# Compressed-interaction network on one core: four pair tiles of layer one in three rounded terms, squares by ScalarE, the last product in two column tiles

**Profiler page.** The page is one execution under the profiler, slowest core; times in us unless marked ns, Lnnn a source line. Parts: engine busy times, 40 slices in busy tenths (PEclk is TensorE's granted clock), DMA queues, the critical chain, the costliest instruction groups (busy, mean ns, idle before and its releaser), DMA issues.

```text
span 1202.1 us, 20288 instructions
## 1 busy us (share of the span) xinstructions
PE 1177.0 (98%) x5041; PEld 922.7 (77%) x5041; DVE 1053.0 (88%) x3169; ACT 783.4 (65%) x2601; POOL 944.5 (79%) x967
## 2 busy tenths in 40 slices
PE   5999999999999999999999999999999999999997
PEld 4677878777777778777777777787777777777787
DVE  5899999999998399999999998399999999999284
ACT  4477777767676277777676776277676677777173
POOL 5588888888887288888888888288888898888274
PEclk9999999999999999999999999999999999999999
DMA  7532252333322222222233221222222332221000
GB/s 209 174 107 70 79 174 73 90 92 98 98 87 54 62 72 87 83 78 88 91 97 97 93 72 49 87 64 79 89 79 90 95 98 95 70 73 60 12 6 3
DMA packets 97825, 101.50 MB, mean 84 GB/s; under 512 B 42980, under 2 KB 56900, under 8 KB 97580
## 3 DMA queue, kind: packets, MB, share of 16 engines
q1 hardware_dynamic: 96556, 99.15, 27.3%
q10 hardware_dynamic: 1152, 1.06, 0.3%
HBM read 93.88 MB, written 1.05 MB: 79 GB/s over the span
## 4 chain that ended last, share of the span: by engine, by line
PE 93%; DVE 5%; issue 1%; DMA 1%; ACT 1%; SPq 0%; DVEq 0%; ACTq 0%
PE p L718 23%; PE p L720 23%; PE p L719 23%; PE o_p L690 9%; PE p L747 5%; DVE acc L599 3%; PE g_p L732 1%; PE g_p L733 1%; PE g_p L734 1%; DVE z L564 1%; PE o_p L682 1%; PE o_p L684 1%; PE o_p L683 1%; PE p L774 1%; DMA gs<-w 1%
## 5 line engine op out<-in xcount | busy, mean ns | idle before, releaser
L599 DVE SCALAR_TENSOR_TENSOR acc<-p,xn,acc 128x128 f32<-128x128 f32 x2564 | 701.7, 338 | 91.8 <-PE p L720 89.2
L450 ACT ACTIVATE tm<-p,xn 128x128 f32<-128x128 f32 x2044 | 581.9, 368 | 206.8 <-PE p L720 205.8
L718 PE MATMUL p<-w1h,o0h 128*128 128x512 f32 (+1 forms) x1280 | 558.5, 436 | 6.9 <-DVE o0l L571 2.0
L720 PE MATMUL p<-w1h,o0l 128*128 128x512 f32 (+1 forms) x1280 | 499.3, 390 | 0.0
L719 PE MATMUL p<-w1l,o0h 128*128 128x512 f32 (+1 forms) x1280 | 498.8, 390 | 0.0
L381 POOL TENSOR_TENSOR su<-su,tm 128x512 f32<-128x512 f32 x255 | 352.6, 1383 | 86.7 <-issue 32.7
L718 PEld LDWEIGHTS p<-w1h,o0h 128*128 128x128 f32 x1280 | 241.6, 189 | 86.8 <-DVE acc L599 36.0
L719 PEld LDWEIGHTS p<-w1l,o0h 128*128 128x128 f32 x1280 | 241.8, 189 | 69.4 <-issue 29.9
L720 PEld LDWEIGHTS p<-w1h,o0l 128*128 128x128 f32 x1280 | 241.3, 189 | 51.5
L369 POOL TENSOR_TENSOR su<-tm 128x512 f32<-128x512 f32 x128 | 173.8, 1358 | 86.7 <-ACT tm L450 81.8
L564 DVE TENSOR_TENSOR z<-xs,xa 128x512 f32<-128x512 f32 (+2 forms) x204 | 209.1, 1029 | 0.6 <-DMA gs<-xr 0.4
(11 more groups left out here) (53 smaller groups left out, 727.9 us busy)
## 6 DMA issues: line engine op xcount, KB each, us to landing
xs<-xp SPq DMA_DIRECT2D x187, 256.0 KB, 3.5
xa<-xq SPq DMA_DIRECT2D x93, 256.0 KB, 2.7
xb<-xr SPq DMA_DIRECT2D x31, 304.0 KB
xd<-xe SPq DMA_DIRECT2D x256, 20.0 KB, 2.0
w2s<-w SPq DMA_DIRECT2D x1, 2496.0 KB, 9.3
xn<-xt SPq DMA_DIRECT2D x31, 78.0 KB, 1.8
gs<-w SPq DMA_DIRECT2D x9, 256.0 KB, 7.1
xs<-xp SPq DMA_DIRECT2D x1, 768.0 KB
```

Source lines behind the costliest of these rows:

```text
L450: mul = act.activation(tm[:, k, S * j:S * j + S], p_p[BANK[g]][:, S * j:S * j + S], ACT.Copy, scale=xn[:, b // BPC % 2, b % BPC, i:i + 1])
L599: dve.scalar_tensor_tensor(out=dst, in0=src, scalar=xn[:, b // BPC % 2, b % BPC, i:i + 1], in1=dst if n >= 2 else t0[:, :] if n else b1row ...
L718: pe.matmul(dst, high, wh, start=True, stop=False)
L720: pe.matmul(dst, low, wh, start=False, stop=True).then_inc(p_ready, 1)
```

**Old kernel.**

- time, median of 3 runs: 1206.15 us (1205.03 to 1207.42)
- the profiled execution's own time: 1203.93 us
- its span: 1202.1 us
- PE busy: 1177.0 us (98%)
- PE weight loads busy: 922.7 us (77%)
- VectorE busy: 1053.0 us (88%)
- ScalarE busy: 783.4 us (65%)
- GpSimd busy: 944.5 us (79%)
- granted TensorE clock, mean: 0.997
- chain that ended last: PE 93%, DVE 5%

**Reference program.**

```python
# x: (1024, 39, 16) float32; F0 = 39, three layers of 128 outputs
x0 = xk = x
for idx, s in enumerate([128, 128, 128]):
    w = weights[idx].reshape(39, fk, s)          # fk = 39, 128, 128
    out = jnp.einsum('bid,bjd,ijs->bsd', x0, xk, w) + biases[idx][None, :, None]
    outs.append(out)
    xk = out
y = jnp.sum(jnp.concatenate(outs[1:], axis=1), axis=-1)      # (1024, 256)
```

**Change tried.**

- `FINE` goes from tiles 2 and 5 to tiles 1, 2, 4 and 5; the rounded parts `zfh` and `zfl` get two buffers each, and the tables of slots are drawn anew. Tiles 0 and 1 are made a chunk earlier (`DVE_AHEAD`).
- The rest's 76 rows are arranged so that each is a square; ScalarE squares them (two activations) where VectorE multiplied two tiles and ScalarE rounded the product. The load of the rest is half as long.
- The last product's 39 fields go by turns to columns 0 to 63 and 64 to 127 of TensorE; ScalarE copies the odd half out and VectorE adds it.
- One of the first weight splits moves from VectorE to GpSimd.

```diff
-DVE_PAIRS = {slot: (n - 1) % NZ for n, slot in enumerate((0, 5, 7, 10, 15, 17, 20))}
-PE_PAIRS = {slot + 8: t for slot, t in DVE_PAIRS.items() if t < NT}
-PE_PAIRS.update({19: 2, 29: 5, 30: NT})
-del PE_PAIRS[18], PE_PAIRS[28]
+DVE_AHEAD = {36: 0, 39: 1}
+DVE_PAIRS = {2: 2, 10: 3, 14: 4, 17: 5}
+PE_PAIRS = {6: 0, 11: 1, 15: 2, 19: 3, 25: 4, 29: 5, 30: NT}
...
-FINE = (2, 5)
-ACT_FINE = {12: 2, 22: 5}
-DVE_FINE = {14: 2, 24: 5}
+FINE = (1, 2, 4, 5)
+ACT_FINE = {2: 1, 6: 2, 18: 4, 21: 5}
+DVE_FINE = {5: 1, 9: 2, 20: 4, 24: 5}
...
-ACT_WEIGHTS = {0: (3,), 1: (4, 5), 2: (6,), 3: (7,), 4: (8, 9)}
-DVE_WEIGHTS = {2: 6, 5: 8}
+ACT_WEIGHTS = {0: (3,), 1: (4, 5, 6), 2: (7,), 3: (8, 9)}
+DVE_WEIGHTS = {2: 6, 5: 9}
...
-        xb = sb("xb", [RK, 2, CH])
+        xb = sb("xb", [RK, CH])
...
-        zfh = sb("zfh", [128, CH], f32r)
-        zfl = sb("zfl", [128, CH], f32r)
+        zfh = sb("zfh", [128, 2, CH], f32r)
+        zfl = sb("zfl", [128, 2, CH], f32r)
...
-            for q in range(1, NW, 2):
+            for q in (1, 3, 5, 7, 8):
                 low_weights(pool, q)
...
-                pool.tensor_tensor(zr[RL:RK, :], zb[RL:RK, :], zr[RL:RK, :].bitcast(f32), ALU.subtract)\
+                pool.tensor_tensor(zr[RL:RK, :], xb[RL:RK, :], zr[RL:RK, :].bitcast(f32), ALU.subtract)\
...
             def high_rest(c):
...
-                act.wait_ge(z_ready, made(st, NT))
+                act.wait_ge(xb_in, 16 * c)
                 act.wait_ge(z_used, used(st - 1, NT))
-                act.activation(zr[:, :], zb[:, :], ACT.Copy).then_inc(zh_ready, 1)
+                act.activation(zr[:, :], xb[:, :], ACT.Square).then_inc(zh_ready, 1)
+                act.wait_ge(zh_ready, 2 * c - 1)
+                act.activation(xb[RL:RK, :], xb[RL:RK, :], ACT.Square).then_inc(zh_ready, 1)
...
             copy_g(NB - 2)
             copy_g(NB - 1)
+            act.wait_ge(y2_summed, len(ENDS))
+            act.activation(y2e[:, :], y2_p[TAIL:2 * TAIL, 0:S], ACT.Copy).then_inc(odd_ready, 1)
...
                         make_pairs(LEAD + c + 1, DVE_PAIRS[slot])
+                    if slot in DVE_AHEAD and c + 2 < NCH:
+                        make_pairs(LEAD + c + 2, DVE_AHEAD[slot])
...
             dve.scalar_tensor_tensor(out=y2t[:, :], in0=b2row[:, :], scalar=float(D), in1=y2_p[0:TAIL, 0:S],
-                                     op0=ALU.mult, op1=ALU.add).then_inc(tail_ready, 1)
+                                     op0=ALU.mult, op1=ALU.add).then_inc(last_ready, 1)
+            dve.wait_ge(last_ready, 3)
+            dve.wait_ge(odd_ready, 1)
+            dve.tensor_tensor(y2t[:, :], y2t[:, :], y2e[:, :], ALU.add).then_inc(tail_ready, 1)
...
             for i in range(F):
-                mm = pe.matmul(y2_p[0:TAIL, 0:S], gs[:, i, 0:TAIL], w2s[:, i, :], start=(i == 0), stop=(i == F - 1))
+                at = i % 2 * TAIL
+                mm = pe.matmul(y2_p[at:at + TAIL, 0:S], gs[:, i, 0:TAIL], w2s[:, i, :], start=(i < 2), stop=(i >= F - 2))
```

More of the change, by code:

```diff
@@ L66 @@
 PE_FIRST.update({12 + t: ((2, t),) for t in range(NZ)})
-DVE_FIRST.update({24 + n: ((3, (n - 1) % NZ),) for n in range(NZ)})
+DVE_FIRST.update({25 + t: ((3, t),) for t in range(NT)})
 PE_FIRST.update({27 + t: ((3, t),) for t in range(NZ)})
 ACT_REST = (27, 2)
-FINE = (2, 5)
-ACT_FINE = {12: 2, 22: 5}
-DVE_FINE = {14: 2, 24: 5}
+FINE = (1, 2, 4, 5)
+ACT_FINE = {2: 1, 6: 2, 18: 4, 21: 5}
+DVE_FINE = {5: 1, 9: 2, 20: 4, 24: 5}
 SPLIT_FIRST = {10: 1, 19: 2}
@@ L87, in made @@
 def made(st, t):
-    return st * NZ + (t + 1 if st <= LEAD else (t + 1) % NZ + 1)
+    return min(st, LEAD + 1) * NZ + max(st - LEAD - 1, 0) * NT + t + 1
 def fine(st, t):
@@ L99, in fined, with fine_before @@
     return (st - LEAD - 2) * len(FINE) + FINE.index(t) + 1
-def last_fine(st, t):
+def fine_before(st, t):
     k = FINE.index(t)
-    return (st, FINE[k - 1]) if k else (st - 1, FINE[-1])
+    return (st, FINE[k - 2]) if k >= 2 else (st - 1, FINE[k - 2])
 def used(st, t):
@@ L182, in cin_kernel @@
         xs = sb("xs", [128, NT, CH])
-        xb = sb("xb", [RK, 2, CH])
+        xb = sb("xb", [RK, CH])
         z = sb("z", [128, ZR, CH])
-        zb = sb("zb", [RK, CH])
-        zfh = sb("zfh", [128, CH], f32r)
-        zfl = sb("zfl", [128, CH], f32r)
+        zfh = sb("zfh", [128, 2, CH], f32r)
+        zfl = sb("zfl", [128, 2, CH], f32r)
         w0fh = sb("w0fh", [128, len(FINE), S], f32r)
@@ L203, in cin_kernel @@
         y2t = sb("y2t", [TAIL, S])
+        y2e = sb("y2e", [TAIL, S])
         w1raw = gs[:, 0:F, 0:S]
-        xb0 = gs[0:REST, 0:2 * BPC, YB - S:YB].rearrange("p (a k) s -> p a k s", a=2)
+        xb0, zb0 = gs[0:REST, 0:BPC, YB - S:YB], gs[0:REST, BPC:2 * BPC, YB - S:YB]
         w0b = tm[:, 0:2, :].rearrange("p a b -> p (a b)")[:, 0:NZ * S].rearrange("p (t s) -> p t s", t=NZ)
@@ L215, in cin_kernel @@
         w2_in, w0_in, bias_in, b1_in, b2_in = sem("w2_in"), [sem(f"w0_in{k}") for k in range(2)], sem("bias_in"), sem("b1_in"), sem("b2_in")
-        tail_ready, last_ready = sem("tail_ready"), sem("last_ready")
+        tail_ready, last_ready, odd_ready = sem("tail_ready"), sem("last_ready"), sem("odd_ready")
         xn_in = [sem(f"xn_in{k}") for k in range(2)]
@@ L219, in cin_kernel @@
         ahead_in = sem("ahead_in")
+        rest_in = [sem(f"rest_in{k}") for k in range(LEAD + 1)]
         first_in = [sem(f"first_in{k}") for k in range(LEAD + 1)]
@@ L259, in load_pairs @@
                     sp.dma_start(xs[:, 2 * k:NT, a:e], xp[:, 2 * k:NT, cols]).then_inc(first_in[st], 16)
-                    for k in range(2):
-                        sp.dma_start(xb0[:, k, a // S:e // S, :],
-                                     xr[0:REST, k, cols].rearrange("p (k s) -> p k s", s=S)).then_inc(first_in[st], 16)
+                    sp.dma_start(xb0[:, a // S:e // S, :],
+                                 xr[0:REST, cols].rearrange("p (k s) -> p k s", s=S)).then_inc(rest_in[st], 16)
                     return
                 if c >= 2:
-                    sp.wait_ge(z_ready, made(st - 1, NT))
-                sp.dma_start(xb[:, :, :], xr[:, :, cols]).then_inc(xb_in, 16)
+                    sp.wait_ge(zr_ready, c - 1)
+                sp.dma_start(xb[:, :], xr[:, cols]).then_inc(xb_in, 16)
                 for t in range(NT):
@@ L337, in _ @@
             pool.memset(xd[:, :, :, :, :, :].bitcast(f32), 0.0).then_inc(xd_set, 1)
-            for q in range(1, NW, 2):
+            for q in (1, 3, 5, 7, 8):
                 low_weights(pool, q)
             def low_rest(c, sums):
-                pool.wait_ge(zh_ready, c)
+                pool.wait_ge(zh_ready, 2 * c)
                 pool.wait_ge(pool_done, sums)
-                pool.tensor_tensor(zr[RL:RK, :], zb[RL:RK, :], zr[RL:RK, :].bitcast(f32), ALU.subtract)\
+                pool.tensor_tensor(zr[RL:RK, :], xb[RL:RK, :], zr[RL:RK, :].bitcast(f32), ALU.subtract)\
                     .then_inc(zr_ready, 1)
@@ L420, in high_rest @@
                 st = LEAD + c
-                act.wait_ge(z_ready, made(st, NT))
+                act.wait_ge(xb_in, 16 * c)
                 act.wait_ge(z_used, used(st - 1, NT))
-                act.activation(zr[:, :], zb[:, :], ACT.Copy).then_inc(zh_ready, 1)
+                act.activation(zr[:, :], xb[:, :], ACT.Square).then_inc(zh_ready, 1)
+                act.wait_ge(zh_ready, 2 * c - 1)
+                act.activation(xb[RL:RK, :], xb[RL:RK, :], ACT.Square).then_inc(zh_ready, 1)
             def high_pairs(st, t):
+                n = fined(st, t)
                 act.wait_ge(z_ready, made(st, t))
-                if fined(st, t) > 1:
-                    act.wait_ge(z_used, used(*last_fine(st, t)))
-                act.activation(zfh[:, :], z[:, (st * NT + t) % ZR, :], ACT.Copy).then_inc(zfh_ready, 1)
+                if n > 2:
+                    act.wait_ge(z_used, used(*fine_before(st, t)))
+                act.activation(zfh[:, n % 2, :], z[:, (st * NT + t) % ZR, :], ACT.Copy).then_inc(zfh_ready, 1)
             def scale_first(b):
@@ L539, in make_pairs @@
                 if c == 0 and t == (0 if st else 2):
-                    dve.wait_ge(first_in[st], 64)
+                    dve.wait_ge(first_in[st], 32)
                 if t == NT:
[L542 to L552, removed]
+                    dve.wait_ge(rest_in[st], 16)
+                    at = slice(a // S, e // S)
+                    dve.tensor_tensor(zb0[:, at, :], xb0[:, at, :], xb0[:, at, :], ALU.mult).then_inc(z_ready, 1)
                     return
@@ L578, in low_pairs @@
                 dve.wait_ge(zfh_ready, n)
-                if n > 1:
-                    dve.wait_ge(z_used, used(*last_fine(st, t)))
-                dve.tensor_tensor(zfl[:, :], z[:, (st * NT + t) % ZR, :], zfh[:, :].bitcast(f32), ALU.subtract)\
+                if n > 2:
+                    dve.wait_ge(z_used, used(*fine_before(st, t)))
```

(28 more changed lines are left out.)

**Effect.** The kernel now needs 0.91% more time.

The changed kernel takes 1216.63 us (median; 1216.36 to 1217.6), the kernel before 1205.59 us beside it: a ratio of 1.0091, 95% interval 1.0073 to 1.0108. It is slower by about 11 us, where 1195.0 us had been predicted. The profiled execution's span is 1214.6 us (1202.1 us before) at a mean granted clock of 0.999 (0.997 before).

What follows compares the result with a forecast made beforehand. It took TensorE to bound the chunks, with VectorE next, and summed 1206.15 - 9.6 + 1.5 + 0.5 (weight split and start roundings) - 4.0 + 0.4 = 1195.0 us, in a range of 1190.5 to 1202.5 us.

Steps and rivals of the forecast that it cites:

- TensorE's saving: In each of 30 chunks, two more tiles in three rounded terms take 0.69 us each, not 0.85: 9.6 us saved.
- The last product in two column halves: At the end, TensorE's 10.20 us last product may fall to near half if the halves overlap: 4 us off.
- the addition behind it: Behind the last product, the copy and the addition add 0.4 us.
- The step that failed: VectorE per chunk: two subtractions of 0.753 us gained, a 1.378 us product lost; 0.13 us more, about 32.75 us.
- one lump at slot 2: ScalarE gets some 1.9 us a chunk more, part of it in one lump at slot 2.
- banks that come free late: Banks come free late now and then; 1.5 us given back over the run.
- the way to the other side: Six banks full, TensorE waits 0.5 us in each of 30 chunks, halves don't overlap: 1212 us; chance of slower 0.05.

**Why the prediction was wrong: VectorE's operations were priced at averages that hold only in the old phase.**

**What was right.** TensorE's saving was put at 0.16 us for each tile that goes from one `f32` product to three rounded ones, 0.32 us a chunk. Among kernels with the new order of slots that is so: with two rounded tiles a chunk takes 34.20 us, with four 33.90 us when ScalarE's second square (12 rows of the rest squared a second time, for their low part) is left out and TensorE isn't held up. The last product in two column halves was put at 4 us less and took 6.25 us in place of 10.20, so 3.95; the addition behind it was put at 0.4 us and took 0.3.

**What came out right by luck.** The sum was 1195.0 us, and with the second square moved to slot 11 the kernel took 1196.2 us, but not by the terms of the sum. Against the kernel before, whose plain chunks (those without layer three) take 34.08 us, that kernel's take 33.97: 0.11 us less and not 0.32, for the new order of slots costs TensorE 0.12 us a chunk by itself (34.20 against 34.08 us with the same two rounded tiles), which the prediction put at nothing. Nearly as much came from where no term looked: the three chunks that also hold layer three take 56.3 us in place of 57.2.

The Trainium skill's page "TensorEngine Tiling (Array Packing)", sections "Theoretical Speedup" and "Key Properties", says that different tiles can run weight loads and matmuls in parallel, with up to twice the speed where a dimension is 64 or less. The trace agrees with the direction: 10.20 / 6.25 = 1.6 times.

**The step that failed.** The prediction said that VectorE gains two subtractions of 0.753 us (the low parts `zfl` of two more tiles) and loses the product of the rest, 1.378 us, so 0.13 us more a chunk, stays the second engine, and holds TensorE up for 1.5 us over the whole run. Measured over nine chunks of the middle, VectorE's busy time went from 32.7 to 33.9 us a chunk, 1.2 us more, in chunks that TensorE alone could do in 33.9, and TensorE was held up for some 20 us. The subtraction took 1237 ns and not 753. These operations have no price of their own: those that read both inputs from SBUF wait until the GpSimd operation under way has ended, and end 0.55 us after it (in 235 of 235 cases before the change, 292 of 295 after it). The 0.753 us was what the two subtractions paid where the old tables of slots had put them: they began when 0.2 us of a short GpSimd addition were left. Of the 1.378 us of the product that went away half was such a wait, for without one it takes 0.68 us. The count, ten such operations in place of nine, was right; their old means were no price for the new places. The four subtractions took 4.9 us a chunk where two had taken 1.5, and the six multiplications, at new places too, 0.7 us less than before (busy time grew by a little less than the sum, as neighbouring records overlap). With GpSimd's long additions cut in two and VectorE's program untouched, the subtraction fell to 812 ns.

**The main cause of the slower time** is that VectorE, three of whose four subtractions meet a long GpSimd addition, falls behind in the chunk: it has no idle time for some 30 us of it, and TensorE, which takes 33.9 us when nothing is late, waits for it about 0.85 us in each plain chunk, 34.74 us on average in place of 34.08 before. It waits behind the subtractions of slots 5 and 9 (0.10 and 0.45 us) and for the low part of tile 4 (0.34 us). The three chunks that also hold layer three, where VectorE has room, got shorter by 0.6 us each. From one rest product to the next, the plain chunks lost 16.9 us together; less 1.7 us for the three, and 3.4 us at the end, plus 0.6 us at the start, that is 12.4 of the 12.5 us between the spans. With two rounded tiles in place of four and all else kept, the time was 1201.4 us and TensorE was busy throughout the chunk.

**What set the bad phase** is ScalarE's second square, 0.63 us at slot 2. Behind it the products that GpSimd adds up come 0.8 us late, and GpSimd's long additions then run just as VectorE comes to the subtractions of slots 5 and 9: 2.8 us for the two against 1.9 us without it. Left out, the kernel took 1193.6 us; moved to slot 11 with all work kept, and with it the GpSimd subtraction that needs it, the kernel took 1196.2 us and the two subtractions 2.0 us. So neither ScalarE's load nor the number of subtractions alone costs the time: four subtractions are borne when they meet GpSimd well, and the square is borne when there are two.

**What the prediction had seen and undervalued.** It named "one lump at slot 2" on ScalarE and gave 1.5 us for banks that come free late; the way to the other side that it told (0.5 us of waiting a chunk and no gain at the end, 1212 us) had the right kind of loss, 15 us where some 20 were measured, at a chance of 0.05. The old trace already had what was needed: the same multiplication took from 0.67 to 1.76 us, and its mean of 1088 ns was far from its shortest. That spread should have opened the question what it depends on.

**How far VectorE's length goes, and what stays open.** With the subtractions of tiles 4 and 5 made over half their columns, and ScalarE's square in place, VectorE lost 0.55 us a chunk and the chunk 0.3 us (1209.1 us): TensorE's wait for tile 4's low part nearly went, and its two waits behind the subtractions of slots 5 and 9 stayed. So an operation of VectorE counts where TensorE waits behind it. The waits that the trace puts down to banks that ScalarE empties (6.2 us from 100 to 1100 us) don't widen the distances between TensorE's starts; a direct cost of ScalarE's lateness is not seen, but no run took it apart from VectorE's. Why the new order of slots costs TensorE 0.12 us a chunk by itself, and why the chunks with layer three got shorter, was not looked into. A longer lead between low part and matmul (one slot, 1213.4 us) is worth 3 us at most.

**What to carry to other kernels.**

Where an instruction's duration in a profile spreads by more than a few per cent, find what it meets before its mean is used as a price: a change that moves it or its neighbour moves its price. Where VectorE and GpSimd both work from SBUF, count VectorE's operations with two SBUF inputs by what is left of GpSimd's operation at their start, and look at what starts GpSimd's operations, even if that is a short operation of a third engine that has time to spare. When an engine is at 96% of a chunk, a shift of 0.8 us elsewhere can cost as much as the change saves, and moving one short operation to another slot can give it back.

**What the runs showed of the hardware.**

- VectorE's 512-column operation with both inputs in SBUF takes 0.68 us with no GpSimd operation beside it, and ends 0.55 us after the end of the GpSimd operation in which it began (235 of 235 cases before the change): up to 1.76 us. It is so for `tensor_tensor` and for `scalar_tensor_tensor` alike (1237 and 1232 ns on average at the same places); with one input in PSUM the second takes 751 ns beside the same GpSimd additions.
- GpSimd pays too: a 128-column subtraction of 0.46 us takes 0.74 us, and a 512-column addition of 1.29 us takes 1.55 to 1.75 us in the changed kernel, when it begins inside a 512-column VectorE operation with two SBUF inputs.
- Two column halves that take `f32` matmuls of 128 columns by turns shorten 39 of them from 10.20 to 6.25 us.
